# A linear-attention block: split f16 projections become fp32 projections, and the prefix sums take projected values

**Trace summary.** How to read it: one execution, slowest core, us unless ns; L and a number is a source line. 1 busy time by engine, 2 the same in 40 slices (tenths; PEclk the granted TensorE clock), 3 DMA queues, 4 the chain that set the end, 5 groups by cost and what they waited for, 6 DMA issues and landing times.

```text
span 115.2 us, 2109 instructions; the slowest of 8 cores (110.3 to 115.2 us)
## 1 busy us (share of the span) xinstructions
PE 91.0 (79%) x780; PEld 74.4 (65%) x780; DVE 79.5 (69%) x182; ACT 59.6 (52%) x106; POOL 68.6 (60%) x74
## 2 busy tenths in 40 slices
PE   0029949999899399949999998296739899999980
PEld 0029926666798278837888876274537787888860
DVE  0400993969989998494499892877798897932632
ACT  4007404769984947940815472069517347946400
POOL 7030004648799289071399899699647652798540
PEclk9999999999999967995999999958985999999999
DMA  3899999999961000000000000000000000000023
GB/s 73 114 298 297 153 284 349 314 282 324 301 213 43 3 0 0 6 0 0 0 0 0 6 3 0 6 0 0 0 0 0 9 0 0 0 6 0 0 71 111
DMA packets 5246, 9.40 MB, mean 82 GB/s; under 512 B 370, under 2 KB 2802, under 8 KB 5236
## 3 DMA queue, kind: packets, MB, share of 16 engines
q1 hardware_dynamic: 5236, 9.27, 27.8%
HBM read 8.74 MB, written 0.52 MB: 80 GB/s over the span
## 4 chain that ended last, share of the span: by engine, by line
PE 44%; DVE 21%; ACT 10%; issue 8%; POOL 7%; DMA 5%; SPq 1%; ACTq 0%; DVEq 0%; POOLq 0%
PE bank L1215 6%; PE bank L1348 6%; DMA wmod<-in_w_mod_a 5%; PE bank L1349 5%; PE bank L1140 4%; PE bank L1105 3%; PE bank L1367 3%; PE bank L1369 3%; DVE k_pre L753 3%; POOL rot L358 3%; ACT o L540 3%; DVE neg L740 2%; PE bank L1170 2%; POOL state L375 2%; PE bank L1174 2%
## 5 line engine op out<-in xcount | busy, mean ns | idle before, releaser
L358 POOL TENSOR_TENSOR rot<-rot,neg 128x512 f32<-128x512 f32 x10 | 15.0, 1499 | 6.7 <-DVE neg L733 6.7
L1170 PE MATMUL bank<-wa_hi,n_hi 128*128 128x256 f16 x56 | 16.6, 296 | 2.0 <-DVE n_lo L719 1.6
L1174 PE MATMUL bank<-wa_hi,n_lo 128*128 128x256 f16 x56 | 16.8, 300 | 0.0
L1172 PE MATMUL bank<-wa_lo,n_hi 128*128 128x256 f16 x56 | 16.7, 298 | 0.0
L348 POOL TENSOR_TENSOR rstd<-var_s,minus_half 128x4 f32<-128x4 f32 (+1 forms) x5 | 6.0, 1200 | 15.2 <-DVE var_s L711 15.2
L1348 PE MATMUL bank<-n_hi,w 128*128 128x256 f16 x64 | 14.3, 273 | 0.6 <-DVE n_lo L935 0.6
L1349 PE MATMUL bank<-n_lo,w 128*128 128x256 f16 x64 | 14.2, 272 | 0.0
L1215 PE MATMUL bank<-k_pre,n 128*128 128x256 f32 x48 | 13.4, 430 | 0.2 <-DVE k_pre L753 0.2
L364 POOL TENSOR_TENSOR n_lo<-o,n_hi 128x512 f16<-128x512 f32 x7 | 9.1, 1297 | 7.2 <-DVE n_hi L716 7.2
L400 POOL TENSOR_TENSOR wf<-wf,x_sb 128x1024 f32<-128x1024 f32 x4 | 10.0, 2494 | 3.2 <-DVE x_sb L849 3.2
L410 POOL TENSOR_TENSOR hid_lo<-n 128x512 f16<-128x512 f32 x7 | 9.1, 1323 | 4.6 <-ACT n L612 4.6
(11 more groups left out here) (144 smaller groups left out, 236.4 us busy)
## 6 DMA issues: line engine op xcount, KB each, us to landing
x_sb<-in_x SPq DMA_DIRECT2D x8, 256.0 KB, 11.8
wmod<-in_w_mod_b SPq DMA_DIRECT2D x1, 1024.0 KB, 14.1
wf<-in_w_up SPq DMA_DIRECT2D x1, 1024.0 KB, 15.5
wf<-in_w_gate SPq DMA_DIRECT2D x1, 1024.0 KB, 17.1
wf<-in_w_down SPq DMA_DIRECT2D x1, 1024.0 KB, 19.1
wa<-in_w_vqg SPq DMA_DIRECT2D x1, 768.0 KB, 13.0
wmod<-in_w_mod_a SPq DMA_DIRECT2D x1, 512.0 KB, 6.2
wa<-in_w_k SPq DMA_DIRECT2D x1, 256.0 KB, 7.2
```

The costliest lines, as they stand in the source:

```text
L358: nc.gpsimd.tensor_tensor(pairs(rot[:, u % 2]), pairs(rot[:, u % 2]), pairs(neg[:, u % 2])[:, :, ::-1], ALU.add)\
L1170: nc.tensor.matmul(dst[:, s], n1_hi[:, g, c, toks], wa_hi[:, c, cols], start=s == 0 and c == 0, stop=False, skip_group_check=True)
L1172: nc.tensor.matmul(dst[:, s], n1_hi[:, g, c, toks], wa_lo[:, c, cols], start=False, stop=False, skip_group_check=True)
L1174: nc.tensor.matmul(dst[:, s], n1_lo[:, g, c, toks], wa_hi[:, c, cols], start=False, stop=False, skip_group_check=True)
```

**Starting point.**

| what | value |
|---|---|
| time, median of 3 runs | 116.77 us (116.36 to 116.97) |
| span of the profiled execution, slowest core | 115.2 us |
| TensorE matmul busy | 91.0 us (79%) |
| VectorE busy | 79.5 us (69%) |
| ScalarE busy | 59.6 us (52%) |
| GpSimd busy | 68.6 us (60%) |
| rope products on VectorE, mean of one | 688 and 680 ns (x10 each) |
| elu on VectorE for a prefix key | 1014 ns |
| low part of a group on GpSimd | 1297 ns (x7) |
| columns of the first modulation on TensorE, from the chain | 3.59 us, from 7.91 us on |
| value bias on TensorE, from the chain | 1.15 + 2.00 us |

**Task.**

```python
mod = (_silu(c) @ wmod).reshape(2, 6, 1, -1)     # sa, ca, ga, sb, cb, gb
h = _layernorm(x) * (1 + ca) + sa
# attention
q = elu(rope(heads(h @ Wq.T + bq))) + 1
k = elu(rope(heads(h @ Wk.T + bk))) + 1
v = heads(h @ Wv.T + bv); g = sigmoid(heads(h @ Wg.T + bg))
# per chunk of 64 tokens, carried along the sequence
S = S + einsum('bhtd,bhte->bhde', k, v); Z = Z + k.sum(axis=2)
out = g * einsum('bhtd,bhde->bhte', q, S) / (einsum('bhtd,bhd->bht', q, Z)[..., None] + 1e-6)
x = x + ga * (out @ Wo.T + bo)
# feed-forward: silu(h2 @ up) * (h2 @ gate) @ down with ternary weights
```

**Change tried.** K and V of a group, or Q and G of an own group, are projected together into two PSUM banks as fp32 products from the unsplit modulated rows. Every prefix group gets projected values, times a validity factor, and k times v is summed in PSUM over all prefix groups. The first two modulation vectors are made by VectorE from a transposed weight and a spread-out condition. The elu takes relu and exp from ScalarE for every unit. The output projection is fp32 as well. Loads and the lists of calls are reordered.

```diff
-ORDER = (0, 1, 2, PG, 3, 4, 5, PG + 1)
+ORDER = (0, 1, 2, PG, 3, 4, PG + 1, 5)
...
+            load_x(ORDER[1])
+            load_x(ORDER[2])
+            sp.dma_start(wmod_t[:], chunked(w_mod_a)).then_inc(s_wmod_a, 16)
+            sp.dma_start(wa[:, :, 0:2 * D], chunked(w_kv)).then_inc(s_wkv, 16)
...
-            def norm_low(k):
-
-                pool.wait_ge(n1_hi_made, k + 1)
-                nc.gpsimd.tensor_tensor(n1_lo[:, ORDER[k]], h32[:, k % 2], n1_hi[:, ORDER[k]], ALU.subtract).then_inc(n1_lo_made, 1)
...
             def exp(u):
 
-                if u < CUT_UNITS:
-                    act.wait_ge(below_zero, u + 1)
-                    nc.scalar.activation(neg[:, u % 2], neg[:, u % 2], ACT.Exp).then_inc(exp_made, 1)
+                act.wait_ge(rope_added, u + 1)
+                nc.scalar.activation(neg[:, u % 2], rot[:, u % 2], ACT.Relu, scale=-1.0).then_inc(minus_below_zero, 1)
+                act.wait_ge(minus_below_zero, u + 1)
+                nc.scalar.activation(neg[:, u % 2], neg[:, u % 2], ACT.Exp, scale=-1.0).then_inc(exp_made, 1)
+
+            def second_half(u):
+
+                g, kind = UNITS[u]
+                quads = lambda t: t.rearrange("p (s h v) -> p s h v", s=TILES, v=QF)
+                act.wait_ge(projected, u + 1)
+                if kind == "q":
+                    nc.scalar.activation(gate_t[:, g - PG].rearrange("p s d -> p (s d)"), unit_half(u, 1), ACT.Tanh, scale=0.5).then_inc(half_read, 1)
+                elif g >= PG:
+                    nc.scalar.activation(v_ext[:, g - PG, :, :, 0:QF], quads(unit_half(u, 1)), ACT.Copy).then_inc(half_read, 1)
                 else:
+                    nc.scalar.activation(v_pre[:, g, :, :, 0:QF], quads(unit_half(u, 1)), ACT.Copy,
+                                         scale=valid[:, TILES * g:TILES * g + 1]).then_inc(half_read, 1)
...
+            def modulation():
+
+                dve.wait_ge(s_wmod_a, 16)
+                dve.wait_ge(silu_made, 1)
+                for j in range(2 * DC):
+                    nc.vector.scalar_tensor_tensor(mod_products[:, j], wmod_t[:, j], 1.0, silu_c[:, DC:DC + D], ALU.mult, ALU.mult,
+                                                   accum_out=mods[:, j:j + 1]).then_inc(mod_sums, 1)
+                dve.wait_ge(mod_sums, 2 * DC)
+                nc.vector.tensor_scalar(shift[:], mods[:, 0:DC], 0.5, None, ALU.mult).then_inc(shift_made, 1)
+                nc.vector.tensor_scalar(ca_scale[:], mods[:, DC:2 * DC], 0.5, 1.0, ALU.mult, ALU.add).then_inc(ca_made, 1)
...
             def project_unit(g, kind):
 
-                u = UNIT[g, kind]
-                pe.wait_ge(*rows_split(POS[g]))
+                u, k = UNIT[g, kind], POS[g]
+                pe.wait_ge(h32_made, DC * (k + 1))
...
+                first = 0 if kind == "k" else 2 * D
+                dst = lambda s, half: unit_half(u, half).rearrange("p (s d) -> p s d", s=TILES)[:, s]
+                for half in range(2):
+                    for s in range(TILES):
+                        for c in range(DC):
+                            nc.tensor.matmul(dst(s, half), h32[:, k % H_SLOTS, c, s * P:(s + 1) * P],
+                                             wa[:, c, first + half * D:first + (half + 1) * D],
+                                             start=s == 0 and c == 0, stop=False, skip_group_check=True)
+                pe.wait_ge(bias_lo, 1)
+                pe.wait_ge(picks_made, 2)
+                for half in range(2):
+                    bias = bias_a[:, first + half * D:first + (half + 1) * D].unsqueeze(1).broadcast_to([P, TILES, D])
+                    last = nc.tensor.matmul(unit_half(u, half).rearrange("p (s d) -> p s d", s=TILES), pick[:], bias,
+                                            start=False, stop=True, skip_group_check=True)
+                last.then_inc(projected, 1)
 
             def sum_prefix(g):
 
                 n = PREFIX_ORDER.index(g)
                 pe.wait_ge(elu_made, UNIT[g, "k"] + 1)
+                pe.wait_ge(half_read, UNIT[g, "k"] + 1)
...
                 for s in range(TILES):
-                    for c in range(DC):
-                        last = nc.tensor.matmul(ps_m[:, c], n1[:, TILES * g + s, c * P:(c + 1) * P], k_pre[:, n % 2, s],
-                                                start=n == 0 and s == 0 and c == 0, stop=n == PG - 1 and s == TILES - 1,
-                                                skip_group_check=True)
-                last.then_inc(m_summed, 1)
+                    for h in range(DC):
+                        for u in range(2):
+                            f = slice(h * P + u * QF, h * P + (u + 1) * QF)
+                            last = nc.tensor.matmul(ps_pre[QF * u:QF * (u + 1), h], k_pre[:, n % 2, s, f], v_pre[:, g, s, 2 * h + u],
+                                                    start=n == 0 and s == 0 and h == 0, stop=n == PG - 1 and s == TILES - 1,
+                                                    skip_group_check=True)
+                last.then_inc(pre_summed, 1)
...
-                    nc.tensor.matmul(ps_y[i][s], o_hi[:, i, c, toks], wo_hi[:, c], start=c == 0, stop=False)
-                    nc.tensor.matmul(ps_y[i][s], o_hi[:, i, c, toks], wo_lo[:, c], start=False, stop=False)
-                    last = nc.tensor.matmul(ps_y[i][s], o_lo[:, i, c, toks], wo_hi[:, c], start=False, stop=c == DC - 1)
+                    last = nc.tensor.matmul(ps_y[s], o_t[:, i, c, s * P:(s + 1) * P], wo_scaled[:, c], start=c == 0, stop=c == DC - 1)
...
+            sum_prefix(3)
+            project_unit(7, "k")
+            project_unit(7, "q")
             project_unit(5, "k")
+            turn_queries(1)
             sum_prefix(4)
+            sum_kv(1)
+            numerator_states(0)
             sum_prefix(5)
-            numerator_states(0)
-            prefix_state()
             numerator(0)
+            numerator_states(1)
+            numerator(1)
```

More of the change, by code:

```diff
@@ L57 @@
 QW = QF + QH
-K, V, Q, G = (slice(D * n, D * (n + 1)) for n in range(4))
+H_SLOTS = 4
 LN_EPS = 1e-5
@@ L201, in block_kernel @@
         w3_cut = [w3[:, n // 2, DC * E // 2 * (n % 2):DC * E // 2 * (n % 2 + 1)] for n in range(CUTS)]
-        h32 = o[:].rearrange("p i s d -> p i (s d)").rearrange("p i (c t) -> p i c t", c=DC)
         abs_junk = w3[:, 2].bitcast(F32)
-        bank = [ctx.enter_context(nc.psum_tensor(f"bank{i}", [P, 512], F32)) for i in range(8)]
-        by_chunk = lambda b: bank[b][:, :].rearrange("p (c t) -> p c t", c=DC)
-        by_tile = lambda b: bank[b][:, :].rearrange("p (s d) -> p s d", s=TILES)
+        banks = [ctx.enter_context(nc.psum_tensor(f"bank_pair{i}", [P, 2, 512], F32)) for i in range(4)]
@@ L210, in block_kernel @@
+        bank = [banks[b // 2][:, b % 2] for b in range(8)]
+        by_chunk = lambda b: bank[b].rearrange("p (c t) -> p c t", c=DC)
         by_head = lambda b: bank[b][:, 0:TILES * DC * QW].rearrange("p (h v) -> p h v", v=QW)
[L211 to L217, removed]
@@ L227, in block_kernel @@
-        s_small, s_ba, s_mask, s_rope, s_wmod_a, s_wmod_b, s_wk, s_wvqg, s_wo = [
-            sem(f"{n}_loaded") for n in ("small", "b_attn", "mask", "rope", "wmod_a", "wmod_b", "w_k", "w_vqg", "w_out")]
+        TURN = (4, 5)
+        PREFIX, MISC = 6, 7
+        ps_pre = bank[PREFIX][:, 0:DC * QW].rearrange("p (h v) -> p h v", v=QW)
+        ps_num = [[by_head(0), by_head(1)], [by_head(2), by_head(3)]]
+        ps_o = [by_chunk(b)[:, :, 0:P] for b in TURN]
+        ps_y = [bank[b][:, 0:D] for b in (PREFIX, MISC)]
@@ new lines, in block_kernel @@
+        ps_n2 = [[bank[b][:, 0:GT] for b in bs] for bs in ((0, 1), TURN)]
+        by_half = lambda b: bank[b].rearrange("p (e t) -> p e t", e=2)
+        ps_up, ps_gate = [by_half(0), by_half(2)], [by_half(1), by_half(3)]
+        ps_y2 = [[bank[PREFIX][:, 0:D], bank[PREFIX][:, D:2 * D]], [bank[MISC][:, 0:D], bank[TURN[0]][:, 0:D]]]
+        ps_mod = bank[MISC][:, 0:2 * DC].rearrange("p (c n) -> p c n", c=DC)
+        s_small, s_ba, s_mask, s_rope, s_wmod_a, s_wmod_b, s_wkv, s_wqg, s_wo, s_bo = [
+            sem(f"{n}_loaded") for n in ("small", "b_attn", "mask", "rope", "wmod_a", "wmod_b", "w_kv", "w_qg", "w_out", "b_out")]
@@ L250, in block_kernel @@
             sem(f"ln1_{n}") for n in ("stats", "mean_var", "var_eps", "rstd", "mean_rstd", "offset", "normalised")]
[L251 to L258, removed]
+        n1_turned, h32_made = sem("n1_turned"), sem("h32_made")
+        projected, rope_multiplied, half_read, rope_added, minus_below_zero, exp_made, elu_made = [
+            sem(n) for n in ("projected", "rope_multiplied", "half_read", "rope_added", "minus_below_zero", "exp_made", "elu_made")]
+        pre_summed, pre_masked = sem("pre_summed"), sem("pre_masked")
         q_turned, q_copied, kv_summed, kv_masked, state_made = [
@@ L276, in block_kernel, with load_bias @@
         batch_tiles = lambda n: slice(TILES * BATCHES[n][0], TILES * (BATCHES[n][-1] + 1))
[L277 to L286, removed]
```

(144 more changed lines are left out.)

581 lines of the change are left out of this document (195 added, 386 removed).

**Outcome.** Change in run time: +5.0%.

The changed kernel took 121.5 us (120.7 to 121.7), the kernel before 116.6 us (115.7 to 117.0) beside it: the ratio is 1.050, interval 1.039 to 1.062, so it is slower.

What follows compares the result with a forecast made beforehand. The prediction took TensorE to set the pace where the change acts. Its terms, 7 + 4 - 3.5 - 6.5, summed to +1 us, for a forecast of 117.8 us, range 111.5 to 122.5 us.

Steps and rivals of the forecast that it cites:

- sum of +1 us: Whole kernel: 7 us more TensorE work plus 4 us exposed chain, less 3.5 us at the start and 6.5 us after numerators.
- Start 3.5 us earlier: Start of the kernel: no weight split and the modulation off TensorE let it begin about 3.5 us earlier.
- TensorE gets 7 us more work ahead of the numerators, and that work sets the time: First projection to numerators: fp32 projections add 17 to 23 us, prefix sums save 8, other work leaves TensorE; net +7 us.
- The last unit's chain is exposed for 4 us more: Ahead of the numerators: the last unit's rope products, rope sum, relu, exp and elu are exposed about 4 us more.
- Numerator to first up product 6.5 us shorter: Between numerator and first up product: without interleaved last projections and split outputs it takes about 12 us, 6.5 us less.
- VectorE and GpSimd lose 15 and 10 us, mostly off the path: VectorE and GpSimd lose about 15 and 10 us of work, mostly off the path once TensorE is the limit.
- The strongest way to a faster kernel: Gapless fp32 products and relieved VectorE and GpSimd close TensorE's waits: numerators at 75 us, time 112.5 us; faster had 0.38.

**Why the prediction was right in direction and too small.**

The main cause of the loss that the runs show is one line of ScalarE's list: the silu table is loaded ahead of the exp of the last prefix unit (a unit is one projection step of a group with its rope and elu), which then needs the exp table loaded again. With that load alone moved behind the exp, TensorE's wait ahead of the last prefix sum was 1.2 us instead of 4.7 us, on all eight cores of each of three executions on three chips, so 3.5 us less. The kernel then took 114.5 us in one execution where the unmoved one took 121.1 and 121.5 us and the kernel before 114.5 us on the same chip; on another chip it took 113.4 us, also in one execution, against 114.9 to 115.9 us before. By single cores with a mean granted clock of 0.89 or more the move brought 2.7 and 4.3 us on two chips, and with it the kernel was 1.9 to 3.0 us under the kernel before on three (a choice of cores that leaves out many of the changed kernel and hardly any of the kernel before). So the rest of the rebuild, taken together, cost nothing there.

The second part of the loss is the granted clock on the chip of the first comparison: there the changed kernel took 55.4 us from its first projection to its last bias products, on another chip 52.1 us, which is 3.3 us less. Why the clock was lower stays open (below). By single cores the unmoved kernel was only 0.8 and 1.3 us over the kernel before on the two other chips where both ran.

So the direction owes much to luck. The forecast gave "slower" a chance of 0.53; its sum of +1 us did not hold the load that cost 3.5 us, and with the load moved the kernel is not slower.

Point by point:

- *Start 3.5 us earlier.* Nearly right: the first projection began at 14.04 instead of 16.81 us, 2.8 us earlier.
- *TensorE gets 7 us more work ahead of the numerators, and that work sets the time.* The first half was about right. From the start of each to the start of what follows it, the ten units took 43.4 us in the trace after (3.89 us each at full clock, 4.1 to 5.7 us where the clock was lower) and the 13 projections ahead of the numerator 23.0 us in the one before; the prefix sums fell from 12.7 to 5.1 us, and value bias and prefix state, 3.9 us, are gone. That leaves about 8.9 us more work. The second half was wrong, and here the reasoning failed. With the V half (the values' part) of the six prefix units' projections left out, about 10 us of work (24 products of 0.43 us), the kernel took 118.5 us with the early load in place (121.5 us with all products, on another chip), and with the load moved besides, the cores' median was 110.0 us, against 109.4 us with all products. The kernel before with fp32 projections alone, about 5.6 us more work, was 1.010 (0.995 to 1.026) of itself. TensorE is busy nearly all the time here (35.7 to 36.0 us between 14 and 50 us), but when its work is taken away, waits for the other engines take up most of what is saved. That the size came out near is luck as well.
- *The last unit's chain is exposed for 4 us more.* This is the step that was mis-sized. The forecast named two rope products, rope sum, relu, exp and elu and did not read what stood ahead of the exp in ScalarE's list. From the start of the last bias products to the last prefix sum it took 10.1 us (median of eight cores), before 2.3 us on all eight cores: 7.8 us more instead of 4. Of this, 3.5 us are the two table loads (2.76 us with the 128x1 activation that serves only to bring in the silu table) and the elu behind them, which they push into a GpSimd subtraction (0.72 us). With the load moved the same stretch took 6.2 and 6.4 us on two chips, about 4 us more than before, which is the size forecast for the chain without the loads.
- *Numerator to first up product 6.5 us shorter.* Nearly right: 5.3 us on the slowest core, where the clock of 0.50 from 78 to 90 us stretched the output projection (3.77 us for its first four products).
- *VectorE and GpSimd lose 15 and 10 us, mostly off the path.* They lost 11 and 17 us. With fp32 projections alone in the kernel before, both lost work, and TensorE's added work cost no time that can be told; so the relief may well have counted, which was not separated.
- *The strongest way to a faster kernel*, fp32 without gaps and waits closed, with numerators at 75 us and 112.5 us in all, did not come; the projections did run nearly without gaps, but the numerators came at 81.67 us. By the forecast's own terms numerators at 75 us, 3.6 us later than before, and 6.5 us less behind them make about 113.9 us, not 112.5.

The Trainium skill, in "ScalarE: Activation LUTs", section "Table sets: the hidden batching unit", advises to do all of one set's functions before switching to the next. The trace agrees: the one exp left behind the silu load cost a second load of 1.28 us. The section "What ACT_TABLE_LOAD costs" there gives about 1283 ns for the load and about 1380 ns of drain in addition for every switch. The first figure agrees, the second does not show here: each load took 1.28 us, the instruction ahead of it ended within 0.03 us of its start, and the next began within 0.02 us of its end.

What is not settled is the clock. On the chip of the first comparison the stretch from first projection to the start of the last bias products took 55.4 us (median of eight cores) in the changed kernel, the same instructions on another chip 52.1 us: the granted clock from 14 to 50 us was 0.87 to 0.96 by core on the first and 0.95 to 1.00 on the other. The kernel before, on the first chip, had 0.91 to 1.00 in that time, with TensorE busy for 30 to 31 of 36 us instead of 36.

The clock may also be why moving the load brought 6.7 us in whole executions, but 3.5 us in the wait. From 66 to 90 us the granted clock was 0.63 to 0.86 on all 24 cores of the three executions profiled with the early load, and 0.93 on 13 of 16 cores of two with the load moved (0.68, 0.77 and 0.86 on the others); in the third execution with the load moved, whose cores had mean clocks of 0.80 to 0.83 over the whole span, it was 0.68 to 0.77. The kernel before, with hardly any wait there, had 0.79 to 0.86. Whether the long wait lowers the clock was not isolated. The slowest core of the unmoved kernel (119.6 us) had a mean clock of 0.871 where another core of the same execution had 0.970 and 112.2 us. These are the two, on the chip on which the stretch took 52.1 us:

```profile
core 0: 119.6 us, clock 0.871
...
core 2: 112.2 us, clock 0.970
```

**What to carry to other kernels.**

When a list of calls is reordered, look at every call that changes an engine's state and ask which unit it now precedes: here a preload cost nothing behind the last user of the old state and ahead of idle time, and 3.5 us of TensorE's wait when it stood ahead of that user. An engine that is 80% busy need not be the limit; leave out a piece of its work and see whether its waits grow by about as much before pricing more work on it. And price the last unit of a pipeline by reading each engine's list between its inputs and its result, not by the unit's own instructions alone.

**What the runs showed of the hardware.**

The same instructions, with TensorE busy all the while, took 55.4 us on one chip and 52.1 us on another, with granted clocks of 0.87 to 0.96 and 0.95 to 1.00; one execution on each was profiled. Leaving out TensorE work did not raise that clock: with the load moved and the V half of the prefix projections left out, the eight cores had 0.73 to 0.97 from 50 to 66 us, although TensorE had been busy for only 28.8 to 31.0 of the 36 us before; with all products they had 0.79 to 1.00 after 35.8 us of 36. Why is open.

An elementwise VectorE instruction with both inputs in SBUF (the last prefix unit's elu) took 1.47 instead of 0.75 us when it began during a GpSimd subtraction; it ended 0.55 us after GpSimd's end. The Trainium skill, "SBUF — State Buffer", section "Who interferes with whom", says that a VectorE instruction with two SBUF inputs contends with a GpSimd instruction that reads SBUF, and calls the port pair that they share an exclusive lock. This trace agrees: most of the elu's undisturbed 0.75 us came after GpSimd's end.
